# Reciprocal square roots of the norms: one GpSimd power each, in place of a ScalarE root and four VectorE steps

**Profiler page.** One profiled execution on the slowest core, in us unless ns is written; L12 is line 12 of the kernel. 1 busy time (PEld: TensorE's weight loads), 2 busy tenths in 40 slices (PEclk: granted clock), 3 DMA queues, 4 the chain that ended last, 5 costly groups with the idle time before them and its releaser, 6 DMA issues.

```text
span 96.6 us, 1607 instructions; the slowest of 8 cores (93.2 to 96.6 us)
## 1 busy us (share of the span) xinstructions
PE 76.0 (79%) x474; PEld 58.4 (61%) x474; DVE 58.2 (60%) x299; ACT 43.5 (45%) x107; POOL 25.6 (26%) x54
## 2 busy tenths in 40 slices
PE   5869319950799995999999999999889969896200
PEld 5659219950798734975698675884558836683100
DVE  0556634759205699999978769787981858000400
ACT  5212950200014354589682496841998159412000
POOL 5070000039004573058933135013610500000000
PEclk9999995799669999999999999999999999985555
DMA  1999989999999500000000000910028000992030
GB/s 40 233 176 134 182 231 320 278 265 239 270 364 296 138 3 0 0 0 0 0 7 3 0 3 8 384 43 3 7 100 334 3 0 31 370 330 91 3 67 11
DMA packets 8323, 11.99 MB, mean 124 GB/s; under 512 B 2994, under 2 KB 4146, under 8 KB 8308
## 3 DMA queue, kind: packets, MB, share of 16 engines
q1 hardware_dynamic: 8308, 11.82, 43.4%
HBM read 7.62 MB, written 4.20 MB: 122 GB/s over the span
## 4 chain that ended last, share of the span: by engine, by line
PE 60%; DMA 13%; SPq 11%; issue 6%; DVE 5%; ACT 2%; DVEq 1%; ACTq 0%
DMA peT<-in_peT 13%; PE bank L1075 12%; PE bank L1043 6%; PE bank L1132 5%; PE bank L1066 4%; PE bank L1074 4%; PE bank L1057 4%; PE bank L1085 4%; SPq L309 3%; PE bank L1121 3%; PE bank L1115 2%; PE bank L1130 2%; PE bank L1135 2%; PE bank L1138 2%; DVE h L733 2%
## 5 line engine op out<-in xcount | busy, mean ns | idle before, releaser
L1075 PE MATMUL bank<-wc_sb,stateT 128*128 128x512 f32 x32 | 16.3, 592 | 0.0
L1043 PE MATMUL bank<-BW,peT 128*128 128x160 f32 x64 | 12.7, 364 | 4.1 <-DMA peT<-in_peT 4.1
L1043 PEld LDWEIGHTS bank<-BW,peT 128*128 128x128 f32 x64 | 11.8, 242 | 4.1 <-issue 4.1
L443 ACT ACTIVATE o_sb<-h,h_sum 128x512 f32<-128x512 f32 x17 | 12.2, 717 | 4.0 <-DVE h L733 3.8
L451 ACT ACTIVATE o_sb<-h,out_bias,out_scale 128x512 f32<-128x512 f32 x17 | 12.4, 804 | 0.3 <-POOL out_bias L388 0.3
L733 DVE SCALAR_TENSOR_TENSOR h<-bank,pe_sb 128x512 f32<-128x512 f32 x16 | 11.0, 686 | 2.1 <-PE bank L1075 1.9
L1057 PE MATMUL bank<-pe_u,k_sb 128*128 128x160 f32 x32 | 7.2, 329 | 3.6 <-DMA k_sb<-in_consts 3.6
L1074 PE MATMUL bank<-w_x,xT 128*128 128x512 f32 x16 | 9.2, 577 | 0.0
L366 POOL TENSOR_SCALAR xT<-xr 128x512 fp32r<-128x512 f32 x3 | 4.5, 1491 | 15.1 <-DMA xr<-in_x_rep 15.1
L1057 PEld LDWEIGHTS bank<-pe_u,k_sb 128*128 128x128 f32 x32 | 5.3, 199 | 5.1 <-DMA k_sb<-in_consts 3.8
L429 ACT COPY pe_u<-bank 128x160 f32<-128x160 f32 x8 | 2.2, 287 | 13.3 <-PE bank L1043 13.3
(11 more groups left out here) (153 smaller groups left out, 160.4 us busy)
## 6 DMA issues: line engine op xcount, KB each, us to landing
out<-o_sb SPq DMA_DIRECT2D x3, 1024.0 KB
peT<-in_peT SPq DMA_DIRECT2D x4, 512.0 KB, 11.8
pe_sb<-in_pe SPq DMA_DIRECT2D x4, 512.0 KB, 14.3
out<-o_sb SPq DMA_DIRECT2D x1, 640.0 KB
xr<-in_x_rep SPq DMA_DIRECT2D x2, 256.0 KB, 9.4
wc_sb<-in_wc SPq DMA_DIRECT2D x1, 512.0 KB, 9.2
xr<-in_x_rep SPq DMA_DIRECT2D x1, 512.0 KB, 15.5
ffn_sb<-in_ffn SPq DMA_DIRECT2D x1, 400.5 KB, 14.4
```

The costliest lines, as they stand in the source:

```text
L443: a.activation(o_sb[:, i, :], h1[:, i, :], ACT.Square, bias=h_sum[:, i:i + 1], scale=-float(D), accum_out=h_sq[:, i:i + 1]).then_inc(h_squ ...
L1043: ins = t.matmul(ps_pe(k), peT[:, k, c, :], BW2[:, c, :], start=(c == 0), stop=(c == DC - 1))
L1075: t.matmul(ps_h[i % 2][:, :], stateT[:, g % 2, c * P:(c + 1) * P], CT, start=False, stop=True).then_inc(h_ready, 1)
```

**Starting point.**

| | before |
|---|---|
| median of 3 runs | 99.36 us (99.03 to 100.36) |
| the profiled execution, its own time | 98.35 us |
| its span | 96.6 us (cores 93.2 to 96.6) |
| PE busy | 76.0 us (79%) |
| DVE busy | 58.2 us (60%) |
| ACT busy | 43.5 us (45%) |
| POOL busy | 25.6 us (26%) |
| share of the chain that ended last: PE | 60% |
| the same: DVE | 5% |
| the same: ACT | 2% |

**Reference program.**

```python
def _layernorm(x, axis=-1, eps=1e-5):
    m = jnp.mean(x, axis=axis, keepdims=True)
    v = jnp.var(x, axis=axis, keepdims=True)
    return (x - m) / jnp.sqrt(v + eps)

h = _L0_tok_ref(x, L0_tok_W)                      # x @ W + position table
h = jnp.concatenate([jnp.broadcast_to(cls_tok, (h.shape[0], 1, h.shape[2])), h], axis=1)
h = h + _L0_attn_ref(_layernorm(h, axis=-1), ...) # B u * inv_decay, cumsum, * decay, C
h = h + _L0_ffn_ref(_layernorm(h, axis=-1), ...)  # thresholds at 0.5, argmax, 3 small layers, one-hot
```

**Modification.** Every `rs = 1/sqrt(ve)` was a ScalarE root, a VectorE reciprocal and three VectorE refinement steps. It is now one GpSimd `tensor_tensor` with the operation `pow` against a tile of -0.5. GpSimd takes `root1(1)` ahead of `split_x(2)`, `root1(2)` ahead of the loop and so ahead of `split_x(3)`, and in the loop `root1(g + 1)` behind `split_x(g + 2)` and ahead of `root2(g)`. The tiles keep no intermediate steps.

```diff
+            g_.memset(neg_half[:, :], -0.5).then_inc(half_ready, 1)
...
+            def root1(g):
+                pool.wait_ge(ve1_ready, g)
+                after(pool, state_scaled, TPG * (g - 1))
+                g_.tensor_tensor(rs1[:, :], ve1[:, :], neg_half[:, 0:TPG], ALU.pow).then_inc(rs1_ready, 1)
+
+            def root2(g):
+                pool.wait_ge(ve2_ready, g)
+                g_.tensor_tensor(rs2[:, 0:tiles(g)], ve2[:, 0:tiles(g)], neg_half[:, 0:tiles(g)], ALU.pow).then_inc(rs2_ready, 1)
...
+            pool.wait_ge(half_ready, 1)
+            pool.wait_ge(cls_step, 3)
+            g_.tensor_tensor(cls_r[:, :], cls_ve[:, :], neg_half[:, 0:1], ALU.pow).then_inc(cls_root, 1)
+            root1(1)
             split_x(2)
...
+            root1(2)
             for g in range(1, G + 1):
                 if g + 2 <= G:
                     split_x(g + 2)
                 nt, T, mine = tiles(g), slice(0, tiles(g)), own(g)
-                pool.wait_ge(root2[3], g)
-                g_.tensor_scalar(out_scale[:, mine], rs2[:, 3, T], 1.0, None, ALU.add)
+                if 2 < g + 1 <= G:
+                    root1(g + 1)
+                root2(g)
+                pool.wait_ge(rs2_ready, g)
+                pool.wait_ge(h_centre, g)
+                g_.tensor_scalar(out_scale[:, mine], rs2[:, T], 1.0, None, ALU.add)
...
-            def sqrt1(g):
-                act.wait_ge(ve1_ready, g)
-                a.activation(sd1[:, :], ve1[:, :], ACT.Sqrt).then_inc(sd1_ready, 1)
-            def sqrt2(g):
-                act.wait_ge(ve2_ready, g)
-                a.activation(sd2[:, 0:tiles(g)], ve2[:, 0:tiles(g)], ACT.Sqrt).then_inc(sd2_ready, 1)
...
-            a.activation(root_of_one[:, :], mean_ones[:, 0:1], ACT.Sqrt)
...
-            def newton(k, sems, n, t, sd, ve, nt):
-                if k:
-                    dve.wait_ge(sems[k - 1], n)
-                if k == 0:
-                    ins = v.reciprocal(t[:, 0, 0:nt], sd)
-                elif k == 1:
-                    ins = v.tensor_tensor(t[:, 1, 0:nt], t[:, 0, 0:nt], t[:, 0, 0:nt], ALU.mult)
-                elif k == 2:
-                    ins = v.scalar_tensor_tensor(t[:, 2, 0:nt], t[:, 1, 0:nt], -0.5, ve, ALU.mult, ALU.mult)
-                else:
-                    ins = v.scalar_tensor_tensor(t[:, 3, 0:nt], t[:, 2, 0:nt], 1.5, t[:, 0, 0:nt], ALU.add, ALU.mult)
-                ins.then_inc(sems[k], 1)
```

More of the change, by code:

```diff
@@ L156, in vit_layer @@
         cls_sb = sb("cls_sb", [P, D + DC])
-        cls_st, cls_mv, cls_ve, cls_sd = (sb(n, [P, w]) for n, w in (("cls_st", 6), ("cls_mv", 2), ("cls_ve", 1), ("cls_sd", 1)))
-        root_of_one = sb("root_of_one", [P, 1])
-        cls_r = sb("cls_r", [P, 4])
+        cls_st, cls_mv, cls_ve = (sb(n, [P, w]) for n, w in (("cls_st", 6), ("cls_mv", 2), ("cls_ve", 1)))
+        neg_half = sb("neg_half", [P, TPG + 1])
+        cls_r = sb("cls_r", [P, 1])
         clsT = sb("clsT", [P, DC])
@@ L177, in vit_layer @@
         q_prod = sb("q_prod", [P, TPG, F])
-        q_sum, ve1, sd1 = sb("q_sum", [P, TPG]), sb("ve1", [P, TPG]), sb("sd1", [P, TPG])
-        rs1 = sb("rs1", [P, 4, TPG])
+        q_sum, ve1, rs1 = sb("q_sum", [P, TPG]), sb("ve1", [P, TPG]), sb("rs1", [P, TPG])
         state_in = sb("state_in", [P, 2, TPG, NS])
@@ L187, in vit_layer @@
         h_sum, h_neg, h_sq = (sb(n, [P, ALL]) for n in ("h_sum", "h_neg", "h_sq"))
-        ve2, sd2, thr = (sb(n, [P, TPG + 1]) for n in ("ve2", "sd2", "thr"))
-        rs2 = sb("rs2", [P, 4, TPG + 1])
+        ve2, rs2, thr = (sb(n, [P, TPG + 1]) for n in ("ve2", "rs2", "thr"))
         out_scale, out_bias = sb("out_scale", [P, ALL]), sb("out_bias", [P, ALL])
@@ L243, in vit_layer @@
             sem(n) for n in ("first_hi", "first_split", "x_hi", "x_split", "u_ready", "w_doubled"))
-        var_summed, var_shifted, ve1_ready, sd1_ready = (sem(n) for n in ("var_summed", "var_shifted", "ve1_ready", "sd1_ready"))
-        root1 = [sem(f"root1_{n}") for n in range(4)]
+        var_summed, var_shifted, ve1_ready, rs1_ready = (sem(n) for n in ("var_summed", "var_shifted", "ve1_ready", "rs1_ready"))
+        half_ready = sem("half_ready")
         state_scaled, scan_ready, carry_ready, stateT_ready = (
             sem(n) for n in ("state_scaled", "scan_ready", "carry_ready", "stateT_ready"))
-        h_ready, h_added, h_centre, h_squared, ve2_ready, sd2_ready, scale_done, o_scaled = (
-            sem(n) for n in ("h_ready", "h_added", "h_centre", "h_squared", "ve2_ready", "sd2_ready", "scale_done", "o_scaled"))
-        root2 = [sem(f"root2_{n}") for n in range(4)]
+        h_ready, h_added, h_centre, h_squared, ve2_ready, rs2_ready, scale_done, o_scaled = (
+            sem(n) for n in ("h_ready", "h_added", "h_centre", "h_squared", "ve2_ready", "rs2_ready", "scale_done", "o_scaled"))
         thr_step, thr_ready, marks_done, row_masked, both_done, masks_done, active_done, sum_done = (
@@ L384, in _ @@
                 nt, T, mine = tiles(g), slice(0, tiles(g)), own(g)
-                pool.wait_ge(root2[3], g)
-                g_.tensor_scalar(out_scale[:, mine], rs2[:, 3, T], 1.0, None, ALU.add)
-                g_.tensor_tensor(out_bias[:, mine], h_neg[:, mine], rs2[:, 3, T], ALU.mult).then_inc(scale_done, 1)
+                if 2 < g + 1 <= G:
[4 more added lines that the diff above has]
+                g_.tensor_scalar(out_scale[:, mine], rs2[:, T], 1.0, None, ALU.add)
+                g_.tensor_tensor(out_bias[:, mine], h_neg[:, mine], rs2[:, T], ALU.mult).then_inc(scale_done, 1)
                 g_.tensor_tensor(op_c[:, T, :], h1[:, mine, X_OP:X_OP + 2], h_neg[:, mine].unsqueeze(2).to_broadcast([P, nt, 2]), ALU.add
@@ L392, in _ @@
                 pool.wait_ge(op_step, g)
-                g_.tensor_tensor(op_y[:, T, :], op_c[:, T, :], rs2[:, 3, T].unsqueeze(2).to_broadcast([P, nt, 2]), ALU.mult
+                g_.tensor_tensor(op_y[:, T, :], op_c[:, T, :], rs2[:, T].unsqueeze(2).to_broadcast([P, nt, 2]), ALU.mult
                                  ).then_inc(op_done, 1)
@@ L488, in _ @@
             copy_pe(1)
-            act.wait_ge(ones_ready, 1)
-            a.activation(root_of_one[:, :], mean_ones[:, 0:1], ACT.Sqrt)
             copy_pe(2)
-            act.wait_ge(cls_step, 3)
-            a.activation(cls_sd[:, :], cls_ve[:, :], ACT.Sqrt).then_inc(cls_root, 1)
             copy_pe(3)
-            sqrt1(1)
             for k in range(TPG, TPG + 2):
@@ L508, in _ @@
                     square(g, 0)
-                    sqrt1(e)
                     square(g, 1)
@@ L513, in _ @@
                     square(g, TPG)
-                    sqrt2(g)
                     copy_pe(TPG + 2)
@@ L623, in cls_mean @@
                 v.tensor_scalar(cls_ve[:, :], cls_mv[:, 1:2], EPS, None, ALU.add).then_inc(cls_step, 1)
-            def cls_norm(k):
-                if k == 0:
-                    dve.wait_ge(cls_root, 1)
-                    v.reciprocal(cls_r[:, 0:1], cls_sd[:, :]).then_inc(cls_step, 1)
-                elif k == 1:
-                    dve.wait_ge(cls_step, 4)
-                    v.tensor_tensor(cls_r[:, 1:2], cls_r[:, 0:1], cls_r[:, 0:1], ALU.mult).then_inc(cls_step, 1)
-                elif k == 2:
-                    dve.wait_ge(cls_step, 5)
-                    v.scalar_tensor_tensor(cls_r[:, 2:3], cls_r[:, 1:2], -0.5, cls_ve[:, :], ALU.mult, ALU.mult).then_inc(cls_step, 1)
-                else:
-                    dve.wait_ge(cls_step, 6)
-                    v.scalar_tensor_tensor(cls_r[:, 3:4], cls_r[:, 2:3], 1.5, cls_r[:, 0:1], ALU.add, ALU.mult).then_inc(cls_step, 1)
             def cls_carry():
-                dve.wait_ge(cls_step, 7)
+                dve.wait_ge(cls_root, 1)
                 dve.wait_ge(cls_state, 1)
-                v.tensor_tensor(carry_cls[:, :], bank[7][:, 0:1], cls_r[:, 3:4], ALU.mult).then_inc(cls_step, 1)
-                dve.wait_ge(cls_step, 8)
+                v.tensor_tensor(carry_cls[:, :], bank[7][:, 0:1], cls_r[:, :], ALU.mult).then_inc(cls_step, 1)
+                dve.wait_ge(cls_step, 4)
                 v.tensor_copy(stateT_cls[:, :], carry_cls[:, 0:1].to_broadcast([P, P])).then_inc(cls_ready, 1)
@@ L663, in u_var_eps @@
                 dve.wait_ge(var_shifted, g)
+                after(dve, rs1_ready, g - 1)
                 v.tensor_scalar(ve1[:, :], ve1[:, :], 0.0, EPS, ALU.max, ALU.add).then_inc(ve1_ready, 1)
-            def newton(k, sems, n, t, sd, ve, nt):
-                if k:
-                    dve.wait_ge(sems[k - 1], n)
-                if k == 0:
-                    ins = v.reciprocal(t[:, 0, 0:nt], sd)
-                elif k == 1:
-                    ins = v.tensor_tensor(t[:, 1, 0:nt], t[:, 0, 0:nt], t[:, 0, 0:nt], ALU.mult)
-                elif k == 2:
-                    ins = v.scalar_tensor_tensor(t[:, 2, 0:nt], t[:, 1, 0:nt], -0.5, ve, ALU.mult, ALU.mult)
-                else:
```

(18 more changed lines are left out.)

**After the run.** New time over old: 1.0915, so slower.

The changed kernel took 108.06 us (median of 10 runs, 107.51 to 109.53) against 99.21 us for the kernel before (median of 10, 98.21 to 100.36): the ratio is 1.0915, with a 95% interval of 1.0857 to 1.0972. The change cost 8.85 us, the difference of the two medians. The profiled execution has a span of 107.3 us on its slowest core, 10.7 us more than the one before. In some executions, of either kernel, the cores of one die run at a lower clock than the rest, and these are left out where times are held against each other: the ratio above is of the others, and the others give 98.87 us for the kernel before on the chip of the first three experiments (one run of seven, against one of four, two of four and none of six of the kernels tried there) and 98.80 us on the chip of the last two (five of seven, against four of four and two of four).

A forecast was written before the change was run, and what follows sets the result against it. From 38 us to the end of group 4's hidden rows TensorE's fixed order was taken as the bound. Group 2's -1.0 and group 3's +1.1 gave about 0.1 us slower: 99.6 us, between 98.6 and 102.0.

The forecast's parts named there:

- The power's price: One GpSimd power in place of root and refinement: estimated 0.5 us, between 0.3 and 2, with no row giving its price.
- a gain of 1.0 us: First norm of group 2: two additions run back to back, scaling starts near 36.1 instead of 37.11, about 1.0 us less.
- the root ends behind the split and the scan starts 1.1 us later: Group 3: root waits for the split ending at 49.07, ends near 49.7; scan starts near 50.1, 1.1 us more.
- the sum: Group 2's -1.0 plus group 3's 1.1: about 0.1 us slower, each further tenth of the power's price adding a tenth.
- Slack at the end of the kernel: Active sums done at 77.51 are counted only at 79.26, so a second norm up to 1.7 us longer costs nothing.
- The strongest case for a slower kernel: Power of 2 us or more loses group 2's gain, adds 2.6 in group 3: about 102.2 us; slower over 2%: 0.22.

The follow-up runs named there:

- the first three experiments: Kernel before with only group 3's first-norm power behind the split: 106.62 us; changed kernel with that power ahead of the split: 97.98; with seven spare matmuls in the wait: 105.53.
- the last two: Changed kernel with seven spare matmuls ahead of group 3's scan and four later: 101.20 us; changed kernel with only the four later: 106.21 us.

**Why the prediction was wrong.**

The main cause, shown: on GpSimd the power for the first norm of group 3 was put behind a token split of 2.85 us that it has nothing to do with. TensorE idled 1.82 us ahead of that group's scan, and all eight cores were then granted half clock. With this one power put alone into the kernel before, at that place, the kernel took 106.62 us (98.87 without it); with all nine powers kept and this one put ahead of the split it took 97.98 us.

- The power's price was estimated at 0.5 us. It is 1.03 us for four columns, 1.19 for five and 0.72 for one, where a GpSimd product of the same width takes 0.20. The Trainium skill, in "GPSIMD Engine Reference", section 4.1 "Engine selection", puts two-input elementwise work on GpSimd at about twice VectorE's time; at this width the products took 0.20 on GpSimd and 0.16 on VectorE, 1.25 times, and here the measurement decides. The power is five times the product. The term was half of what it should be, and that explains little: with 1.03 in it the forecast's own sum gives about 0.6 us slower, not 8.85.
- For the first norm of group 2 a gain of 1.0 us was forecast, as two additions on VectorE no longer have refinement steps between them. From the start of the last step of the variance to the first scaling it took 2.82 us before and 2.07 after: 0.75 us less, and TensorE's wait for it fell from 1.00 to 0.29 us. Right in mechanism, three quarters of the size.
- For group 3 it was forecast that the root ends behind the split and the scan starts 1.1 us later. The wait was seen and placed rightly; it was 1.82 us, and the power's price explains 0.5 of the 0.7 us between them.
- The step that failed is the sum: "-1.0 + 1.1, about 0.1 us slower, and each further tenth of the power's price adds a tenth". (Added to the 99.36 us of the kernel before this gives 99.5, and the forecast said 99.6; nothing hangs on it.) It took a wait of TensorE to cost its own length and no more. In the trace the 1.82 us wait is followed by 4.44 us lost at half clock up to the next group's gather, and by 3.93 us in a second half-clock stretch. With spare matmuls in the wait and in two later idle times, which leave the wait as it is, the kernel took 101.20 us, 2.4 more than the kernel before on that chip: of the 8.85 us about 2.4 are the wait (1.9) and small delays, and the rest, about 6.4, is the clock. The Trainium skill says in "TensorE: Matmul & The Clock Gate", section "What's actually happening", that the array's clock is gated between two levels by how busy it has been of late; the granted 1.00 before the wait and 0.50 behind it agree.
- Slack at the end of the kernel was forecast to absorb a second norm of group 4 that is up to 1.7 us longer. Nothing speaks against it: with all powers kept and the one of group 3 put ahead of its split, the active sums are done at 77.50 us and counted only at 79.2, and the kernel lost nothing.
- The strongest case for a slower kernel, a power of 2 us or more and about 102.2 us, named the wrong lever: 1.03 us was enough, and the price alone, in all nine norms, cost nothing once the order was changed.

**What to carry to other kernels.**

Where TensorE is the bound, a new wait near 2 us is to be priced twice, once as its length and once with the matmuls behind it at half clock: here a wait of 1.8 us came with a loss of 8.85. When work moves to an engine with a queue in order, look up in its timeline what stands ahead of the new instruction and when the input is ready; here the input waited 3.2 us, and a swap of two blocks brought 10 us (108.06 to 97.98, on two chips). Spare matmuls in the idle times tell how much of a loss is wait and how much is clock; here it took them in three places.

**What the runs showed of the hardware.**

- An idle time of 1.8 us on TensorE (1.74 to 1.84), between stretches in which it was busy almost throughout, was followed by a granted clock of 0.50 on all eight cores in each of three kernels: the changed one, the one with a single power, and the one with late spare matmuls alone. It lasted 6.8 to 13.7 us, though TensorE was busy again at once. At that level four matmuls of 80 columns took 1.07 us instead of 0.60.
- A somewhat shorter idle time did no such harm. In the kernel before TensorE idled 0.50 to 1.61 us ahead of the scan of group 2, and none of the eight cores fell from 1.00. This is the row of the core with the longest one:

```profile
37.42 1.17 PE L1066 MATMUL bank<-k_sb,state_in 128*128 128x128 f32 x8 [1.61 <-DVE state_in L696]
```

In the kernel with a single power one core idled 1.50 us at this scan without harm and 1.76 us at the next with it. Whether the length decides, or what ran around it, was not tested.
- Idle times of 0.32 and 0.36 us, which are in the kernel before too and did no harm there, stood ahead of a second half-clock stretch on seven of eight cores of the changed kernel and on three of eight when only the first wait was filled; with two spare matmuls in each it came on none, in two kernels. Why the same short idle times matter in one kernel and not in the other is not settled.
- A GpSimd power costs 0.72 us for one column and 1.03 for four, so most of it is not in the columns.
